# Diagonal blocks of B placed by small DMAs, convolution taps in the idle Y bank, and a new timetable

## The edit

For every chunk but the first, the four VectorE multiplications that wrote `bd` are gone. ScalarE copies the transposed B once from PSUM to a new SBUF tile `bt`, and SyncE issues 32 DMAs for each chunk (`sp_bd`), each of 4 partitions, which place it in the diagonal blocks of `bd` in pieces of 4 floats. The other blocks are zeroed once by GpSimd. The convolution's projection and its taps leave bank PA and use the bank of `Y` that is idle (`conv_bank`). Both tables of the shared banks are new, and on every engine the work beside the scans has other steps; the taps of one group are now spread over two odd steps, and the first two groups of a chunk are done two chunks ahead.

```diff
--- before.py
+++ after.py
-BANK_A = {0: [("xp", 1, 0)], 2: [("trc", 2, 1)], 3: [("o", -2, 1)], 4: [("xp", 1, 1)], 7: [("z", 1, 0)],
-          8: [("xp", 1, 2)], 12: [("xp", 1, 3)], 16: [("dbc", 1, 0)], 20: [("bt", 1, 0)], 24: [("z", 1, 2)],
-          26: [("ut", 1, 0)], 28: [("yt", 0, 0)], 29: [("yt", 0, 1)], 30: [("z", 1, 3)]}
-BANK_B = {1: [("trc", 2, 0)], 2: [("o", -2, 0)], 4: [("ut", 0, 1)], 5: [("yt", -1, 3)], 6: [("dt", 0, 2)],
-          9: [("ut", 0, 2)], 10: [("res", -1, 0)], 14: [("res", -1, 1)], 16: [("dt", 0, 3)], 19: [("ut", 0, 3)],
-          20: [("dt", 1, 0)], 22: [("z", 1, 1), ("otr", -1, 0)], 23: [("otr", -1, 1)], 24: [("hl", -1, 0), ("trc0", 2, 0)],
-          26: [("hl", -1, 1), ("trc0", 2, 1)], 28: [("ht", -1, 0)], 29: [("yt", 0, 2)], 30: [("dt", 1, 1)]}
+BANK_A = {0: [("z", 0, 3)], 2: [("o", -2, 1)], 4: [("yt", -1, 3)], 7: [("z", 1, 0)], 10: [("ut", 0, 2)], 11: [("res", -1, 1)],
+          12: [("trc0", 2, 0)], 13: [("trc0", 2, 1)], 16: [("z", 1, 1)], 18: [("dbc", 1, 0)], 22: [("bt", 1, 0)],
+          24: [("otr", -1, 0)], 25: [("otr", -1, 1)], 27: [("hl", -1, 1)], 30: [("z", 1, 2)]}
+BANK_B = {0: [("o", -2, 0)], 2: [("ut", 0, 1)], 3: [("trc", 2, 0)], 4: [("yt", -1, 2)], 5: [("trc", 2, 1)], 6: [("dt", 0, 2)],
+          8: [("res", -1, 0)], 15: [("yt", 0, 0)], 16: [("dt", 0, 3)], 20: [("ut", 0, 3)], 21: [("yt", 0, 1)], 24: [("dt", 1, 0)],
+          26: [("hl", -1, 0)], 28: [("ut", 1, 0)], 29: [("ht", -1, 0)], 30: [("dt", 1, 1), ("yt9", 0, 2)]}
...
+        bt = sb("bt", [P, NR, J, RT])
...
+        def conv_bank(v):
+
+            return Y[1] if v == G + 1 else Y[(v + 1) % 2]
...
-            if g == 0:
-                e.wait_ge(s_bd, NR * c + p + 1)
+            if g == 0 and c == 0:
+                e.wait_ge(s_bd, p + 1)
+            if g == 0 and c:
...
-        def pe_xp(e, c, g):
-            e.wait_ge(s_pa_out, a_use["xp", c, g])
+        def pe_xp(e, v):
+            c, g = divmod(v, G)
+            bank = conv_bank(v)
+            if v < G + 3:
+                e.wait_ge(s_z0_out, TB)
+                e.wait_ge(s_yx_out, v - G)
+            else:
+                e.wait_ge(s_gm, v - G - 2)
             if g == 0:
                 for kk in range(KD):
-                    _, n, _, out = bank_of("trc", c, kk)
-                    e.wait_ge(out, n + 1)
+                    e.wait_ge(*released("trc", c, kk))
             for kk in range(KD):
-                mm = e.matmul(PA[:, :], w_in[:, kk, g * P:(g + 1) * P], xnT[c % 2][:, kk, :], start=(kk == 0),
+                mm = e.matmul(bank[:, :], w_in[:, kk, g * P:(g + 1) * P], xnT[c % 2][:, kk, :], start=(kk == 0),
                               stop=(kk == KD - 1))
-            mm.then_inc(s_pa, 1)
+            mm.then_inc(s_yx, 1)
 
...
+        def act_bt(e, c):
+            bank, n, done, out = bank_of("bt", c, 0)
+            e.wait_ge(done, n + 1)
+            e.wait_ge(s_bdd, 16 * KT * (c - 1))
+            e.activation(bt[:, :, :, :], bank[:, 0:J * FX].rearrange("p (j f) -> p j f", j=J)[:, :, R:R + N].rearrange(
+                "p j (r n) -> p r j n", r=NR), ACT.Copy).then_inc(out, 1)
 
...
-        def dve_bd(e, c, p):
+        def dve_bd(e, p):
...
             for c in range(NQ):
                 for s in range(S):
                     k = S * c + s
                     if on(c):
                         dve_scan(e, k)
+                    if c == 0 and s == 1:
+                        dve_delta(e, 0, 1)
+                    if c == 0 and s in (1, 5, 9, 15):
+                        for kk in range(K - 1):
+                            dve_tap(e, (4, 5, 6, 7)[(1, 5, 9, 15).index(s)], kk)
+                    if s == 1 and c and on(c + 1):
+                        dve_tap(e, G * c + 5, 2)
+                    if c and on(c + 1):
+                        if s == 5:
+                            dve_tap(e, G * c + 6, 0)
+                            dve_tap(e, G * c + 6, 1)
+                        if s == 7:
+                            dve_tap(e, G * c + 6, 2)
+                        if s == 13:
+                            dve_tap(e, G * c + 7, 0)
+                            dve_tap(e, G * c + 7, 1)
+                        if s == 15:
+                            dve_tap(e, G * c + 7, 2)
+                    if on(c + 2):
+                        if s == 23:
+                            dve_tap(e, G * c + 8, 0)
+                            dve_tap(e, G * c + 8, 1)
+                        if s == 25:
+                            dve_tap(e, G * c + 8, 2)
+                        if s == 29:
+                            dve_tap(e, G * c + 9, 0)
+                        if s == 31:
+                            dve_tap(e, G * c + 9, 1)
+                    if s in (1, 3) and on(c - 2):
+                        dve_shared(e, c - 2, s // 2)
+                    if s == 3 and on(c - 1):
+                        dve_gate(e, c - 1, 3)
+                    if s == 7:
+                        dve_delta(e, c, 2)
+                    if s == 17:
+                        dve_delta(e, c, 3)
+                    if s in (11, 19, 27):
+                        dve_gate(e, c, s // NP - 1)
                     if on(c - 1):
-                        if s == 3:
-                            dve_gate(e, c - 1, 3)
-                    if s == 3 and on(c - 2):
-                        dve_shared(e, c - 2, 0)
-                        dve_shared(e, c - 2, 1)
-                    if on(c):
-                        if s == 7:
-                            dve_delta(e, c, 2)
+                        if s == 11:
+                            dve_residual(e, c - 1, 0)
+                        if s == 15:
+                            dve_residual(e, c - 1, 1)
                         if s == 17:
-                            dve_delta(e, c, 3)
-                        if s in (11, 19, 27):
-                            dve_gate(e, c, s // NP - 1)
-                    if s == 1 and c == 0:
-                        dve_delta(e, 0, 1)
-                    if s == 13 and on(c - 1):
-                        dve_residual(e, c - 1, 0)
+                            dve_stats2(e, c - 1, 0)
+                        if s == 19:
+                            dve_stats2(e, c - 1, 1)
+                        if s == 21:
+                            dve_aggr2(e, c - 1)
+                        if s == 27:
+                            dve_top(e, c - 1, 0)
+                        if s == 29:
+                            dve_top(e, c - 1, 1)
+                    if on(c + 3):
+                        if s == 9:
+                            dve_stats(e, c + 3, 0)
+                            dve_stats(e, c + 3, 1)
+                        if s == 21:
+                            dve_aggr(e, c + 3)
                     if on(c + 1):
-                        if s in (1, 5, 9, 13):
-                            for kk in range(K - 1):
-                                dve_tap(e, c + 1, s // 4, kk)
-                        if s == 21:
-                            dve_bd(e, c + 1, 0)
-                            dve_bd(e, c + 1, 1)
+                        if s == 25:
                             dve_delta(e, c + 1, 0)
-                        if s == 23:
-                            for p in range(2, NR):
-                                dve_bd(e, c + 1, p)
                         if s == 31:
                             dve_delta(e, c + 1, 1)
-                    if on(c - 1):
-                        if s == 15:
-                            dve_stats2(e, c - 1, 0)
-                            dve_residual(e, c - 1, 1)
-                        if s == 17:
-                            dve_stats2(e, c - 1, 1)
-                        if s == 19:
-                            dve_aggr2(e, c - 1)
-                        if s == 25:
-                            dve_top(e, c - 1, 0)
-                        if s == 27:
-                            dve_top(e, c - 1, 1)
-                    if on(c + 3):
-                        if s == 7:
-                            dve_stats(e, c + 3, 0)
-                        if s == 11:
-                            dve_stats(e, c + 3, 1)
-                        if s == 25:
-                            dve_aggr(e, c + 3)
...
+            e.memset(bd[:, NR:2 * NR, :, :, :], 0.0).then_inc(s_zero, 1)
...
+        def sp_bd(e, c):
+
+            e.wait_ge(*released("bt", c, 0))
+            if c == 1:
+                e.wait_ge(s_zero, 1)
+            else:
+                e.wait_ge(s_bx, QC * (c - 1))
+            lo = NR * c % BR
+            for t in range(KT):
+                e.dma_start(bd[t:P:KT, lo:lo + NR, :, t, :],
+                            bt[t:P:KT, :, :, :]).then_inc(s_bdd, 16)
...
+                    if on(c + 1):
+                        if s == 21:
+                            sp_c(e, c + 1)
+                        if s == 22:
+                            sp_bd(e, c + 1)
...
+                    if s == 2:
+                        pe_ut(e, c, 1)
```

(175 more changed lines are left out.)

267 lines of the change are left out of this document (86 added, 181 removed).

## What the kernel has to compute

```python
B, L, DM, ED, N, R, K = (2, 256, 256, 512, 16, 64, 4)
...
xz = jnp.einsum('bld,ed->ble', x, in_proj_w)
xp, z = (xz[..., :ED], xz[..., ED:])
xc = jax.lax.conv_general_dilated(xp.transpose(0, 2, 1), conv_w, window_strides=(1,), padding=[(K - 1, 0)], feature_group_count=ED, dimension_numbers=('NCH', 'OIH', 'NCH'))
xc = jax.nn.silu(xc.transpose(0, 2, 1))
dBC = jnp.einsum('ble,fe->blf', xc, x_proj_w)
dt, Bm, Cm = (dBC[..., :R], dBC[..., R:R + N], dBC[..., R + N:])
delta = jax.nn.softplus(jnp.einsum('blr,er->ble', dt, dt_proj_w) + dt_proj_b)
A = -jnp.exp(A_log)
dA = jnp.exp(delta[..., None] * A)
BX = delta[..., None] * Bm[:, :, None, :] * xc[..., None]
...
_, hs = jax.lax.associative_scan(comb, (dA, BX), axis=1)
y = jnp.einsum('blen,bln->ble', hs, Cm) + D * xc
out = jnp.einsum('ble,de->bld', y * jax.nn.silu(z), out_proj_w)
...
x = x + _L0_attn_ref(_layernorm(x, axis=-1), ...)
x = x + _L0_ffn_ref(_layernorm(x, axis=-1), ...)
```

## The kernel as it stood

| | |
|---|---|
| median of 3 runs | 1703.87 us (1703.63 to 1705.25) |
| the profiled execution | 1708.54 us, span 1706.6 us |
| VectorE busy | 1546.8 us (91%) |
| TensorE busy (matmul) | 1474.5 us (86%) |
| GpSimd busy | 1373.7 us (80%) |
| ScalarE busy | 1260.4 us (74%) |
| granted TensorE clock, mean | 0.981 of full |
| DMA queue of the data, share of 16 engines | 17.2% |

### One profiled run, no edit

How to read it: one execution, slowest core, us unless ns; L and a number is a source line. 1 busy time by engine, 2 the same in 40 slices (tenths; PEclk the granted TensorE clock), 3 DMA queues, 4 the chain that set the end, 5 groups by cost and what they waited for, 6 DMA issues and landing times.

```text
span 1706.6 us, 38017 instructions
## 1 busy us (share of the span) xinstructions
PE 1474.5 (86%) x15138; PEld 1129.3 (66%) x15138; DVE 1546.8 (91%) x1833; ACT 1260.4 (74%) x2053; POOL 1373.7 (80%) x991
## 2 busy tenths in 40 slices
PE   7788989888899888988889988898989888898776
PEld 4556666666766666766666766666667666667665
DVE  4888999999999999999999899999989989998885
ACT  5877677887777778787777877788677777777651
POOL 1788788887879788897888878888787987879783
PEclk9999999999999999999999999999999999999999
DMA  4103021130302203031030301203031120302101
GB/s 141 61 2 124 1 100 51 39 113 2 124 26 79 73 14 137 2 112 38 39 112 2 137 13 70 82 15 137 2 112 39 39 99 2 113 25 87 64 14 39
DMA packets 45863, 105.89 MB, mean 62 GB/s; under 512 B 9649, under 2 KB 35121, under 8 KB 37490
## 3 DMA queue, kind: packets, MB, share of 16 engines
q1 hardware_dynamic: 45682, 103.42, 17.2%
HBM read 86.10 MB, written 17.30 MB: 61 GB/s over the span
## 4 chain that ended last, share of the span: by engine, by line
DVE 34%; PE 31%; ACT 18%; issue 13%; POOL 1%; DVEq 1%; SPq 1%; DMA 0%; ACTq 0%; POOLq 0%
DVE hs L851 29%; ACT da L542 10%; PE BX L215 10%; PE PA L257 4%; PE Y L237 4%; PE PA L282 2%; DVE PA L881 2%; PE PB L330 2%; PE PB L282 1%; PE PB L305 1%; PE PB L347 1%; ACT xp L575 1%; PE PA L291 1%; ACT xc L646 1%; PE PB L339 1%
## 5 line engine op out<-in xcount | busy, mean ns | idle before, releaser
L1120 POOL TENSOR_TENSOR hs<-hs,cb 128x1024 f32<-128x1024 f32 x512 | 1207.4, 2365 | 183.3 <-DVE hs L851 162.0
L542 ACT ACTIVATE da<-delta,a_neg 128x512 f32<-128x512 f32 x1024 | 667.6, 711 | 83.4 <-DVE hs L851 82.4
L851 DVE TENSOR_TENSOR_SCAN hs<-da,hlast,BX 128x512 f32<-128x512 f32 x512 | 613.4, 1261 | 56.5 <-PE BX L215 55.6
L851 DVE TENSOR_TENSOR_SCAN hs<-da,BX 128x512 f32<-128x512 f32 x512 | 582.6, 1201 | 52.1 <-PE BX L215 51.0
L237 PEld LDWEIGHTS Y<-ident,hs 128*128 128x128 f32 x4096 | 471.3, 142 | 98.1 <-issue 71.0
L237 PE MATMUL Y<-ident,hs 128*128 128x128 f32 x4096 | 523.8, 275 | 5.4 <-POOL hs L1120 5.3
L215 PE MATMUL BX<-bd,uT 32*128 32x128 f32 x8192 | 302.9, 284 | 155.0 <-DVE hs L851 152.6
L215 PEld LDWEIGHTS BX<-bd,uT 32*128 32x128 f32 x8192 | 253.7, 187 | 214.0 <-DVE hs L851 208.1
L575 ACT ACTIVATE xp<-PA 128x512 f32<-128x512 f32 x60 | 35.9, 598 | 125.9 <-PE PA L257 125.9
L257 PE MATMUL PA<-xnT,w_in 128*128 128x512 f32 x240 | 120.8, 626 | 4.2 <-ACT gate L600 3.4
L1116 POOL COPY hlast<-hs 128x2 f32<-128x2 f32 x256 | 47.9, 187 | 90.2 <-DVE hs L851 90.0
(11 more groups left out here) (169 smaller groups left out, 1467.2 us busy)
## 6 DMA issues: line engine op xcount, KB each, us to landing
cb<-c_scratch SPq DMA_DIRECT2D x64, 1024.0 KB, 4.6
x<-in_x SPq DMA_DIRECT2D x16, 512.0 KB, 3.8
x_scratch<-x2T SPq DMA_DIRECT2D x16, 512.0 KB, 2.6
xt<-in_x SPq DMA_DIRECT2D x15, 512.0 KB, 3.9
out<-x SPq DMA_DIRECT2D x15, 512.0 KB, 2.9
w_in<-in_in_wT SPq DMA_DIRECT2D x1, 1024.0 KB, 10.3
c_scratch<-dbc SPq DMA_DIRECT2D x64, 8.0 KB, 1.5
x2n<-in_x SPq DMA_DIRECT2D x1, 512.0 KB, 4.9
```

What stands on the lines that cost most here:

```text
L542: e.activation(da[:, k % DR, q, :], delta[:, g, :], ACT.Exp, scale=a_neg[:, g, n:n + 1]).then_inc(s_da, 1)
L851: e.tensor_tensor_scan(hs[:, k % HR, q, :], da[:, k % DR, q, :], BX[:, :].rearrange("p (t n) -> p n t", n=RT)[:, n % RT, :], hlast[:, g, n ...
L1120: e.tensor_tensor(hs[:, k % HR, :, :], hs[:, k % HR, :, :], cb[:, Q * p:Q * p + Q, :], ALU.mult).then_inc(s_hc, 1)
```

## A guess before measuring

VectorE was taken to set the pace, in turn with TensorE over the single BX buffer. Chunks of 96 us plus 3 allowed, 99 against about 102, gain about 48 us over 16: 1656 us, between 1630 and 1698.

## On the chip

The edit saved 3.7% of the run time.

| | before | after |
|---|---|---|
| median | 1704.56 us (1703.63 to 1709.18, 4 runs) | 1642.35 us (1638.6 to 1647.03, 4 runs) |
| the profiled execution | 1708.54 us, span 1706.6 | 1638.6 us, span 1636.5 |

The ratio is 0.9631, with a 95% interval of 0.9599 to 0.9663: 62 us less. The profiled execution of the kernel after is the quickest of its four and that of the kernel before the slowest of its four, so the difference of the spans (70 us) is larger than that of the medians.

The account below looks back on a forecast made before the run.

Parts of the forecast that it names:

- a gap of at least 1.30 us: VectorE between pairs of steps: four scans, 4.55 us, plus 1.30 us waiting; starts 5.85 us apart, about 6.1 in odd chunks.
- the loss sat in gaps with three taps: VectorE's gaps with 2.2 to 2.9 us of other work, three taps of 0.75 us and more: excess 6 us a chunk.
- the writes of `bd` count 40 us: On VectorE, 60 bd writes at 0.67 us go, 40 us in all; VectorE alone would gain about 95 us.
- The allowance of 3 us a chunk: TensorE, busy 94% at 96 us a chunk, will deliver BX late: 3 us a chunk added, making 99 us.
- the sum: Whole loop: chunks fall from about 102 to 99 us, a gain of 3 us times 16, about 48 us.
- The small DMAs: SyncE's 32 DMAs a chunk cost 14 us to issue, against some 28 us available, so expected in time.
- The strongest way to slower: DMA queue: about 1.5 us each in turn, 48 us a chunk, BX waits 20; near 1950 us; chance of slower 0.10.

## Looking back

### Why the prediction was right

**The main cause.** A pair of steps is four scans on VectorE and a gap, in which TensorE refills the one buffer of `BX`. VectorE's other work costs time where a gap holds more than some 1.4 us of it. From the second chunk on the change lets no gap hold more than that, and this took two things at once: 40 us of VectorE work removed, and the rest spread evenly. With the three taps of a group back in one gap, and nothing else changed, the kernel took 1674.26 us, 31.9 more than the kernel after. With the four writes of `bd` back on VectorE (from PSUM, all in the gap after step 23) it took 1682.01 us, 39.7 more, and 21 less than before. In the old timetable the same DMAs bring 1.5 us (1702.27 against 1703.77). Together it is 1704.56 to 1642.35.

The granted clock is not the cause. Chunks in which TensorE had its full clock throughout went from 99.84 to 95.32 us (even) and from 102.92 to 98.54 (odd); 14 such gains are 62 us, an estimate that agrees with the medians.

**What was predicted, point by point.** The forecast was 1656 us, between 1630 and 1698; measured were 1642.35.

- That a pair of steps is four scans and a gap of at least 1.30 us, so 5.85 us in even chunks and about 6.1 in odd ones, held: 11 of the 16 pairs of an even chunk now take 5.91 us or less, and the chunk takes 95.4 us where 16 floors would be 93.6. An odd chunk takes 99.1 where the floors make 97.4.
- That the loss sat in gaps with three taps was right: they give 3.5 of the 4.5 us that an even chunk gained at full clock. Putting the taps back into one gap, with nothing else changed, cost 31.9 us.
- That the writes of `bd` count 40 us could have misled: it is what they are worth in the new timetable only. In the old one, without them, the gap after step 21 fell by 0.40 us, but the pairs around the gap after step 23 came to start 6.87 us apart instead of 6.37 (even chunks at full clock), because TensorE's `BX` there stood behind a copy by ScalarE that came no sooner (BX came 11.38 us after the first scan two pairs back, and 11.48 without the writes). The rule of 1.4 us alone missed that; from it 6 us were expected and 1.5 were measured.
- The allowance of 3 us a chunk for a busy TensorE was too large. It is the mis-sized term of the sum. Measured were 1.8 us above the floors in even and 1.7 in odd chunks (1.7 and 1.1 at full clock), although TensorE is about as busy as was reckoned, 735 of 800 us or 92%. Much of what remains begins at ScalarE. The gap after step 5 keeps 0.75 us over its floor; there the scan waited 0.61 us for the exponentials, which stand on ScalarE behind the convolution's two instructions (the second is the first row) and two copies to `ygT`:

```profile
843.45 0.66 ACT L614 ACTIVATE Y<-Y,w_conv 128x512 f32<-128x512 f32 x1
844.04 0.59 ACT L704 ACTIVATE ygT<-PB 128x512 f32<-128x512 f32 x1
844.52 0.60 ACT L704 ACTIVATE ygT<-PA 128x512 f32<-128x512 f32 x1
845.00 1.34 ACT L577 ACTIVATE da<-delta,a_neg 128x512 f32<-128x512 f32 x2
846.22 0.60 ACT L593 ACTIVATE xnT<-PB 128x512 f32<-128x512 f32 x1
846.70 1.34 ACT L577 ACTIVATE da<-delta,a_neg 128x512 f32<-128x512 f32 x2
```

  The gap after step 25 keeps 0.40 us, where TensorE stood 1.44 us for ScalarE's normalized tile before it could go on to BX:

```profile
902.17 0.63 PE L365 MATMUL PA<-ident,x2n 128*128 128x128 f32 x4 [1.44 <-ACT x2n L713]
```

- The sum took the gain 16 times. The first chunk gained nothing (106.2 to 106.7 us) and the last 1.1; the 14 between gained 4.4 to 4.5 us each at full clock. Three us times 16 is 48, and 4.45 times 14 is 62: the two errors pull apart, and the larger one, the allowance, wins. In part the forecast of 48 owes its nearness to that.
- The small DMAs were expected to be issued in 14 us a chunk and to land in time. Their issue takes 18.5 us, 0.58 each, and ends about 10 us before the next chunk's first scan, which came at its floor; nothing waited for them. The strongest way to slower, DMAs that go through one by one, did not come.

**What stays open.** The new timetable alone brings 21 us; how much of that is the order of the banks and the taps in the idle bank of `Y`, apart from the even gaps that they make possible, was not measured on its own. Nor was where else the writes could stand: with a PSUM source they were tried in one full gap only, and some gaps of the new timetable hold less than 1.4 us (0.6 after step 21), so spread out they might cost less than 39.7 us. A kernel with the taps together and the writes on VectorE from PSUM is missing too; 31.9 and 39.7 add up to 72, ten more than the whole gain. The writes in the full gap also brought stretches at half clock in every even chunk of the table, and how much of the 39.7 us they make was not separated. The two gaps that held no taps and were late before, after steps 3 and 7, fell by 0.36 and 0.51 us in even chunks.

### What to carry to other kernels

Where the bottleneck engine pauses regularly for another one, measure the pause and list the work in each, from start to start of the main operation. Work is free up to the pause, and costs its full time beyond it; so removing work and spreading it can be worth little one without the other (1.5 and 21 us here, 62 together). Before removing an operation, look whether the wait behind it ends by another engine: then the wait takes its place (0.65 us of waiting became 2.3 here). Before comparing single gaps, see that both had the same granted clock: here the same gap took 6.37 us at full clock and 7.63 at half.

### What was unexpected of the hardware

A VectorE multiplication of 128x512 float32 took 0.68 us with one operand in PSUM and one in SBUF, with GpSimd at work beside it. With both operands in SBUF the two engines took turns. Fifty of 60 such writes began under a GpSimd product of 2.36 us and ended 0.54 to 0.56 us after it, the longest after 2.79 us. The other ten took 0.68 us, and the product that began within 0.23 us of their start took 2.69 to 2.80 us instead of 2.36. The kernel with four such writes a chunk took 1720.65 us, with the same four from PSUM 1682.01. The Trainium skill, "SBUF — State Buffer", section "Who interferes with whom", has the rule for this, that the ports VectorE shares with GpSimd are an exclusive lock; both kinds of case agree with it.

480 DMAs of 4 partitions in pieces of 16 bytes added 32,640 packets (45,682 to 78,322 on the queue) but only 1.5 points of the DMA engines' time (17.2% to 18.7%), of which part is the shorter span: in the old timetable the same DMAs made it 18.2%. The large loads of `cb` beside them took 4.8 instead of 4.6 us to land.
